# A graph layer and a mixture of experts on one core: the first-layer bias as a row of W1, x added by an adding transfer, and the block loop one block deeper

**Profile.** One profiled execution on the slowest core, in us unless ns is written; L12 is line 12 of the kernel. 1 busy time (PEld: TensorE's weight loads), 2 busy tenths in 40 slices (PEclk: granted clock), 3 DMA queues, 4 the chain that ended last, 5 costly groups with the idle time before them and its releaser, 6 DMA issues. The chain is left out here.

```text
span 2005.9 us, 31508 instructions
## 1 busy us (share of the span) xinstructions
PE 1440.2 (72%) x7680; PEld 1122.9 (56%) x7681; DVE 1138.2 (57%) x2565; ACT 367.5 (18%) x1069; POOL 997.3 (50%) x1066
## 2 busy tenths in 40 slices
PE   0926676577777687788888502677788898999994
PEld 0714455455555565666666401465666676777773
DVE  6665555565665676666676448577453633433343
ACT  0710000000000000000000001233233243344341
POOL 0047777777777777777777202113344303300252
PEclk9967777887878888988988855788788899999997
DMA  5245555555555555555555482223343333422474
GB/s 164 93 116 154 148 146 148 153 149 153 142 146 152 156 150 152 144 144 153 152 149 152 129 310 91 89 86 118 124 132 103 102 113 105 132 90 80 124 210 126
DMA packets 184702, 274.87 MB, mean 137 GB/s; under 512 B 41235, under 2 KB 133652, under 8 KB 184027
## 3 DMA queue, kind: packets, MB, share of 16 engines
q0 software_dynamic: 47040, 130.12, 23.7%
q1 hardware_dynamic: 128178, 133.41, 20.7%
q10 hardware_dynamic: 9324, 9.69, 1.7%
HBM read 202.71 MB, written 70.40 MB: 136 GB/s over the span
## 5 line engine op out<-in xcount | busy, mean ns | idle before, releaser
L615 POOL DMA_INDIRECT msg<-h_src_table,idx x784 | 754.5, 962 | 247.6 <-issue 247.6
L824 PE MATMUL ps_agg<-msg,sel_e 128*128 128x260 f32 x2336 | 650.9, 444 | 73.9 <-DVE sel_e L726 73.8
L824 PEld LDWEIGHTS ps_agg<-msg,sel_e 128*128 128x128 f32 x2336 | 514.8, 224 | 188.7 <-DVE sel_e L726 92.1
L702 DVE TENSOR_TENSOR msg<-msg,ps_w 128x2048 f32<-128x2048 f32 x98 | 223.3, 2278 | 0.3 <-ACT ps_w L625 0.3
L726 DVE SCALAR_TENSOR_TENSOR sel_e<-ps_col,block_base,dst_f 128x1024 f32<-128x1024 f32 x146 | 187.1, 1282 | 42.4 <-issue 42.4
L625 ACT ACTIVATE ps_w<-score 128x32 f32<-128x32 f32 x98 | 19.7, 201 | 950.9 <-DVE score L696 950.9
L1104 POOL DMA_INDIRECT S<-y_sorted,slot_i x84 | 80.8, 962 | 218.6 <-DMA y_sorted<-yb 147.4
L1583 PE MATMUL ps_y<-w2h,hh 128*128 x504 | 162.6, 323 | 28.6 <-DVE hl L1405 28.6
L801 PE MATMUL ps_tab<-node_parts,sel_n 128*128 x1168 | 51.6, 176 | 181.7 <-DVE sel_n L669 175.0
L1405 DVE TENSOR_TENSOR hl<-ps_t,hh 128x256 fp32r<-128x256 f32 x252 | 95.2, 418 | 135.0 <-ACT hh L1182 134.8
L669 DVE TENSOR_SCALAR sel_n<-row_b,node_id 128x1024 bf16<-128x1024 int16 x146 | 71.5, 512 | 174.4 <-issue 168.2
(11 more groups left out here) (193 smaller groups left out, 1882.7 us busy)
## 6 DMA issues: line engine op xcount, KB each, us to landing
row_b<-dst SPq DMA_DIRECT2D x98, 256.0 KB, 3.5
xb<-x_sorted SPq DMA_DIRECT2D x126, 128.0 KB
y_sorted<-yb SPq DMA_DIRECT2D x126, 128.0 KB, 1.7
msg<-h_src_table,idx POOLq DMA_INDIRECT x784
h<-in_W ACTq DMA_DIRECT2D x32, 256.0 KB, 2.8
w_dram<-w2s SPq DMA_DIRECT2D x32, 256.0 KB
h_src_table<-hs SPq DMA_DIRECT2D x7, 910.0 KB, 4.3
xs<-in_x SPq DMA_DIRECT2D x7, 896.0 KB, 5.6
```

Source lines behind the costliest of these rows:

```text
L615: nc.gpsimd.indirect_dma_start(out=msg[:, u, r, :], out_offset=None, in_=table, in_offset=bass.IndirectOffsetOnAxis(ap=idx[:, u, r:r + 1], ...
L702: nc.vector.tensor_tensor(h4, h4, ps_w[:, u % 2, 0:ET * HEADS].rearrange("p (r h) -> p r h", h=HEADS).unsqueeze(3) .to_broadcast([P, ET, H ...
L824: m = nc.tensor.matmul(ps_agg[:, slot, 0:ROW], sel_e[:, slot, r, :], msg[:, u, r, :], start=r == 0, stop=r == ET - 1)
```

**Timings so far.**

| | us |
|---|---|
| median of 3 runs (lowest, highest) | 2009.09 (2008.68, 2009.16) |
| the profiled execution, its own time | 2007.86 |
| its span, first to last instruction | 2005.9 |
| mean granted clock | 0.846 |

**Task.**

```python
# x: 6250 nodes x 256; 100000 edges src -> dst, sorted by dst; 4 heads of 64
def gnn(x, W_src, W_dst, att_src, att_dst, bias, ln_gamma, ln_beta, prelu_w):   # x is already layer-normed
    e = leaky_relu(a_src[src] + a_dst[dst], 0.2)
    alpha = softmax of e over the edges of each dst
    out = segment_sum(alpha[:, :, None] * h_src[src], dst) + bias
    out = layernorm(out) * ln_gamma + ln_beta
    return where(out > 0, out, prelu_w * out)

def ffn(x, Wg, bg, bias, W1, b1, W2, b2):                 # x is already layer-normed; 8 experts, top 2
    gate = x @ Wg + bg + bias
    w = softmax of the two largest of gate, zero elsewhere
    h = relu(einsum('td,edh->teh', x, W1) + b1)           # 256 -> 512
    y = einsum('teh,ehd->ted', h, W2) + b2                # 512 -> 256
    return einsum('td,te->td', y, w)

x = x + gnn(layernorm(x), ...)
x = x + ffn(layernorm(x), ...)
```

**Patch.**

- **Bias as a row of W1.** A layer-normed row sums to zero, so W1's row 0 can be subtracted from all its rows without changing the product; then row 0 is free to hold b1, with a 1 in column 0 of x (`xn2[..., 0:1]` is set to 1.0 and `second_norm` writes columns 1 to 255). The bias matmul of the first layer goes. The gate's weights are treated likewise, and its bias add goes. The shift of W1 is made in stage 2: each of the 16 turns has three more transfers (row 0 broadcast, two rows of partition 0) and one more VectorE subtraction.
- **x.** For groups 0 and 1 x is loaded and VectorE adds it; for groups 2 to 6 a transfer from GpSimd adds x in place in `S` (line 1095 of the changed kernel).
- **First norm** goes to ScalarE (seven activations of 256 columns per group); VectorE keeps two operations of 1792 columns (`affine`).
- **Counting** of taken places leaves GpSimd: TensorE sums `both` over tiles with six more small matmuls, and VectorE keeps the running count.
- **Filling `x_sorted` with zeros** (four transfers of 1 MB) goes from stage 3 to the start of stage 2.
- **The load of W2 and the bias rows** are issued by ScalarE, at step 2.
- **The block loop is one block deeper.** In step b TensorE does the first layer of block b + 2 (before: b + 1), the hidden transpose of b + 1, then the second layer of b; `hh` and `hl` have two buffers; VectorE does `x_low` and `hidden_low` ahead of the group's work, not around it; SyncE stores block b before it loads block b + 5 (before: loads b + 4, then stores b).
- START, ORDER_STEP and MERGE_STEP get new values, and parts after the first norm sit one step later.

```diff
-START = [0, 13, 20, 27, 34, 41, 62]
-BLK0 = START[0] + 27
-ORDER_STEP = [38, 52, 53, 90, 91, 92, 94]
+START = [0, 11, 19, 28, 36, 45, 60]
+BLK0 = START[0] + 28
+ORDER_STEP = [37, 47, 49, 74, 75, 76, 90]
...
                         if behind == 2 and u == 5:
-                            dve.wait_ge(w1_high, i + 1)
-                            nc.vector.tensor_tensor(w1l[:].rearrange("p e k n -> p (e k) n")[:, bass.ds(i, 1), :], h32[:, 0:1, :],
-                                                    w1h[:].rearrange("p e k n -> p (e k) n")[:, bass.ds(i, 1), :].bitcast(F32), ALU.subtract).then_inc(w1_used, 1)
+                            dve.wait_ge(row0_ready, i * 16 + 16)
+                            dve.wait_ge(less_in, i * 32 + 32)
+                            nc.vector.tensor_tensor(h32[:, 0, :], h32[:, 0, :], w2s[:, 1, :].bitcast(F32), ALU.subtract).then_inc(w1_shifted, 1)
...
+                def load_w2():
+                    for g in range(DIRECT, GRP):
+                        act.wait_ge(sums_out[g], 16)
+                    act.wait_ge(scaled, DIRECT)
+                    for part, weights in enumerate((w2h, w2l)):
+                        for v in range(2):
+                            half = slice(v * NX // 2, (v + 1) * NX // 2)
+                            act.dma_start(weights[:, half, :, :].bitcast(F32), w2_dram[:, part, half, :, :]).then_inc(w2_loaded, 16)
+
+                def load_biases():
+                    act.wait_ge(bpart_ready, 1)
+                    for part in range(3):
+                        act.dma_start(b2_dram[part].rearrange("(p c) -> p c", c=16), bpart[:, part, :]).then_inc(bpart_out, 16)
+                    act.wait_ge(bpart_out, 48)
+                    act.dma_start(bias_rows[:], b2_dram).then_inc(bias_in, 16)
+
+                def first_norm(g, lo, hi):
+                    if lo == 0:
+                        act.wait_ge(n1_ready, g + 1)
+                    for j in range(lo, hi):
+                        nc.scalar.activation(S[:, g % 3, j, 0:D], S[:, g % 3, j, 0:D], ACT.Identity,
+                                             bias=nmr1[:, j:j + 1], scale=rstd[:, 0, j:j + 1]).then_inc(n1_done, 1)
...
                 def add_x(g):
-                    pool.wait_ge(x3_in, 16 * (g + 1))
-                    nc.gpsimd.tensor_tensor(S[:, g % 3, :, 0:D], S[:, g % 3, :, 0:D], X[:], ALU.add).then_inc(x1_ready, 1)
+                    pool.wait_ge(pos_ready, g + 1)
+                    if g > DIRECT:
+                        pool.wait_ge(x_added, 16 * (g - DIRECT))
+                    nc.gpsimd.dma_start(S[:, g % 3, :, 0:D], x_tiles[:, g * TG:(g + 1) * TG, :], accum_op=ALU.add).then_inc(x_added, 16)
...
                 def ranks(g):
-                    pe.wait_ge(taken_ready, g + 1)
+                    pe.wait_ge(both_ready, g + 1)
...
                 def first_layer(b):
-                    nc.tensor.matmul(ps_h[:], ones6[:, 0, :], bias_rows[:].rearrange("q (e n) -> q e n", n=HID)[:, e, :], start=True, stop=False)
                     pe.wait_ge(xl_ready, b + 1)
...
                     if b is not None:
-                        if b + 2 + XB < NBLK:
-                            load_block(b + 2 + XB)
                         store_block(b)
+                        if b + 3 + XB < NBLK:
+                            load_block(b + 3 + XB)
```

382 lines of the change are left out of this document (206 added, 176 removed).

**After the run.** Run time went down by 2.3%.

| | before | changed |
|---|---|---|
| median of 4 runs each, us | 2009.12 (2008.68 to 2009.41) | 1964.01 (1957.28 to 1967.79) |
| profiled execution, us | 2007.86 | 1957.28 |
| its span, us | 2005.9 | 1955.3 |

The changed kernel is faster: the ratio is 0.9772, with a 95% interval of 0.9745 to 0.9799. The forecast was 1940 (1905 to 1985), so the sign is right and the range holds the time; the gain is 45 us where 69 were forecast.

What follows compares the result with a forecast made beforehand. GpSimd's gathers bound stage 2, a chain through group 0 the start of stage 3, TensorE the blocks. Terms: -47 bias, -22 clock, +5 waits, -4 start, +1 stage 2, +2 prologue, -4 half-speed bias matmuls: -69, 1940 us (1905 to 1985).

Steps and rivals of the forecast that it cites:

- its own signs of being wrong: VectorE waiting on the adding transfer at every group, block pitch staying 4.4, or stage 2 ending later than 1141.
- The bias matmul: First layer on TensorE: dropping it saves 0.37 us in each of 126 blocks, 47 us (40 to 58).
- The waits, 77: TensorE's remaining waits in the block stage: sum 77, plus 4, against 76 before; +5 us.
- norms on ScalarE: TensorE waits for ScalarE's norms in the block stage: second norm 28 us, first norm 6.
- SyncE: the two later chunk changes ... 2 + 5: Block stage: pad transfers and load now behind a block's store, load starting some 4 us later; waits 2 + 5 us.
- Merges and late orders: 2: Block stage: merges and late orders make TensorE wait 2 us.
- The clock, -22: TensorE in the block stage: shorter waits lose less clock speed; 22 of some 44 us go.
- Stage 2, +1: Stage 2: new subtraction falls in VectorE's spare time in 15 turns; the last turn costs 1 us (0 to 5).
- The start of stage 3, -4: Stage 3: ScalarE held by W2 and bias stores until about 1182; first transpose at 1261.5, 4 us earlier (0 to 14).
- The adding transfer: Groups' x in stage 3: takes 12 us (6 to 17), late for groups 5 and 6, costing TensorE 6 (0 to 25).
- the deeper loop hides more: Block stage: deeper loop hides most group work, 45 of 77 us of waits gone, about 1908 (1895 to 1920); chance 0.20.
- The slower rivals: Stage 3's adding transfer takes far longer: still a gain at 1960 to 2004, chance 0.15; slower than before, chance 0.08.

Runs made afterwards that it cites:

- experiment 1: Changed kernel with one bias matmul (three rows of zeros) put back ahead of each first layer: 1993.5 us, ratio 0.9923 to the kernel before.
- experiment 5: Changed kernel with SyncE's load of a block's rows ahead of the store of a finished block again: 1943.2 us, ratio 0.9684 to the kernel before.
- experiment 6: Changed kernel with chunk 0's merges moved out of the steps with scatters and chunk 1's begun three steps later: 1953.0 us, ratio 0.9717.
- the first run of experiment 7: Changed kernel with stage 2's new subtraction of W1's row done for 1 column instead of 512: 1955.5 us, ratio 0.9722.
- experiment 7: Two runs on the changed kernel: new subtraction on 1 column instead of 512, 1955.5 us; W1's subtractions with one input in PSUM, 1959.6 us.
- experiment 4: Changed kernel with ScalarE's bias stores, its wait for them and the load of the rows moved behind group 0's first norm: 1950.9 us, ratio 0.9713.
- all four edits together: Changed kernel with bias stores behind the first norm, load ahead of store, merges away from scatters, W1's shift through PSUM: 1917.4 us, ratio 0.9536.

**Why the forecast was right, and where it was wrong.**

- **The whole.** The range of 80 us holds the time, but the forecast was 24 us short of it, and one of its own signs of being wrong came true: stage 2 ends at 1144.1, later than 1141. Of the other signs the pitch (3.90, for 3.95 to 4.10) and the sum of the waits (91, for 77) missed, and the granted clock (0.89, for above 0.88), the waits on `taken` and the start of ScalarE's norm, counted from the end of stage 2, came out as said.
- **The bias matmul: mis-sized twice.** The step took 0.37 us a block; it is 0.50 (experiment 1), with 0.09 and 0.10 for the switches on its two sides, for which I had 0.05 in all. The rows had most of it: 0.65 - 0.24 is 0.41, with the switch behind the bias, and the "up to 0.46" of the forecast stands in no row. But it took all 126 blocks at the full price, and only 30 (medians) to 32 (block stage) of 63 us arrive. "TensorE is the bound in those blocks and nothing covers it" holds for 40 of the later blocks (17 of 20 us) and fails for those beside the groups' work (9 of 29.5) and in part for the last 25 (6.6 of 12.5). The two errors go against each other, so that 47 is no further off is luck.
- **The waits, 77: 91.** Before, all rows of that view make 81, of which the forecast counted the five largest, 76; so 10 us more waits and not 1. Choices 8.8 for 10, and norms on ScalarE 25.5 for 34 (28 + 6) were sized well or high. The step "SyncE: the two later chunk changes ... 2 + 5" was the wrong one: they cost 4.5 + 6.8, and the order of load and store costs 14 us of waits in all and 20.6 in the stage (experiment 5). "Merges and late orders: 2" was the other: merges whose gathers are queued behind GpSimd's scatters cost 6.5 and 5.3 us in two places, and without them the sum is 8 us lower (experiment 6). Chunk 1 took 11.8 for 9; the last section shows scatters of group 2 that took 3.8 us longer, and no run tests what that is worth. The step-by-step pass asked for VectorE's and ScalarE's work and left out that GpSimd's pace stays the same when TensorE's step shrinks.
- **The clock, -22: about -9, or nothing.** The missing share of the granted clock times the stretch is 57 us before 1600 and 2 after it in the kernel before, and 37 and 12 in the changed kernel: 58.5 against 49.2. The granted clock is 0.89 in the first part, as forecast, but 0.96 in the second, where long waits for rows now stand. It also varies: the first run of experiment 7, with the same block stage, lost 59.5. So the term that carried a third of the forecast gain brought 9 us in one execution and nothing in another.
- **Stage 2, +1: +7.8.** The step said that the subtraction falls in VectorE's spare time. It does; the cost is on GpSimd, which is the pace (experiment 7). The trace of the kernel before held the sign of it: one gather in each of 15 turns was already long there (1.26 us in the mean). The Trainium skill has a rule for it (SBUF — State Buffer, "Who interferes with whom"): a VectorE instruction with two inputs in SBUF contends with a GpSimd instruction that reads SBUF. The trace agrees, if a gather, whose indices lie in SBUF, counts as such a reader: 1.26 us beside such a subtraction, 0.95 with one input in PSUM. The same section infers that a `tensor_tensor` leaves the writing of a transfer's descriptors alone; here transfers that GpSimd issues do get longer beside one, and the measurement decides. Which part of the gather is held up, no run shows.
- **The start of stage 3, -4: -2.3.** Held by ScalarE until 1183 (less the 7.8 us of stage 2) as forecast; experiment 4 shows the price of the hold, 13 us. One reading was off: the 18.9 us of the earlier trace rows is the median of two transfers, and the last part of W2 landed 21.5 us after its issue, at 1182.7.
- **The adding transfer.** 12 us forecast, 9.1 to 11.5 measured; it is waited for at group 6 alone, 3.4 us on VectorE, and SyncE, which stores the sum, holds a block's load behind it: 3.6 on TensorE, where 6 were forecast. That it is worth nothing against a plain load and VectorE's addition was not in the forecast. By the Trainium skill's rule of two reads (Collectives: The Full Stack, "Why ReduceScatter is half of AllGather") and the 5.2 us of a plain load, the landing is estimated at 10.4 us; the median of 9.7 agrees, but no run has a plain transfer of this size from GpSimd to compare with.
- **Rivals.** That the deeper loop hides more is refuted in this order of SyncE's transfers; with the order put right it is 1943 (experiment 5), and only all four edits together come to the 1920 at which that rival began. The slower rivals did not happen. The 24.35 us behind one of them is not one 1 MB store's issue: the row is four stores together, the longest 16.1.

**What to carry to other kernels.**

When the engine that sets the pace is made faster, go through every queue whose pace stays fixed (here 14 scatters at one in 1.26 us, and eight pad transfers in 6 us) and ask which waiter now arrives early; a saving per block is worth its full size only where nothing else runs beside. Work put into an engine's spare time is free only if it takes nothing from the engine that is the bound, so look for instructions of the bound that are already longer beside work of that kind. Keep small transfers, and waits for them, out of the queue in front of the first work of a stage.

**What the runs showed of the hardware that I had not expected.**

- A gather issued by GpSimd takes 0.95 us alone, and 1.26 to 1.29 in the mean, up to 1.43, while VectorE subtracts 512 columns with both inputs in SBUF (0.69 us); with one input in PSUM it stays at 0.95.
- In stage 3 scatters beside operations of 1792 columns are long too: four beside the division by the sums (L1274) took 2.05 us in the mean, where one takes 0.96 otherwise. One of the four:

```profile
1393.66 2.02 DVE L1274 TENSOR_TENSOR S<-S,rden 128x1792 f32<-128x1792 f32 x1
1394.23 2.29 POOL L1103 DMA_INDIRECT x_sorted<-xn,slot_i  x1 [0.31 <-issue]
```

  The 98 scatters took 1116 ns in the mean, and 983 in the kernel before, which has such operations too, but none of them beside a scatter. Three long ones among the fourteen of group 2 make 3.8 us, and the rows of chunk 1 wait for these scatters.
- A matmul of 3 rows in bf16 among the others costs 0.32 us and 0.09 to 0.10 us on either side of it; of 6 rows it was the same 0.32.
- A 256 KB broadcast from DRAM in each of 16 turns cost nothing measurable in a stage that moves 150 GB/s in all.
- An adding transfer of 896 KB from GpSimd held its queue 1.78 us and landed after 9.1 to 11.5; a plain load of as much by SyncE landed after 5.2 in the kernel before.
